# Counts of the first 304 bins of an edge sort taken as differences of summed signs on ScalarE

**Profile.** One profiled execution on the slowest core, in us unless ns is written; L12 is line 12 of the kernel. 1 busy time (PEld: TensorE's weight loads), 2 busy tenths in 40 slices (PEclk: granted clock), 3 DMA queues, 4 the chain that ended last, 5 costly groups with the idle time before them and its releaser, 6 DMA issues. The chain is left out here.

```text
span 10010.0 us, 146301 instructions
## 1 busy us (share of the span) xinstructions
PE 7709.4 (77%) x36512; PEld 5428.8 (54%) x36512; DVE 6209.0 (62%) x15413; ACT 1504.9 (15%) x3731; POOL 5189.2 (52%) x5339
## 2 busy tenths in 40 slices
PE   0009997888878888788878887788888858888899
PEld 0005552333333333688874474477768847777666
DVE  7989996766767777555544454457873334444454
ACT  0001113333300000000001121123330011111121
POOL 0007706666667777677767717726667710000565
PEclk9999998989989999555559968868985556666899
DMA  1018995666656566322224463346764422222465
GB/s 42 13 21 297 323 335 201 229 229 229 229 192 224 213 222 220 97 60 61 60 58 114 118 183 90 94 122 158 178 170 129 127 64 59 56 55 55 127 161 142
DMA packets 1505284, 1440.56 MB, mean 144 GB/s; under 512 B 1092401, under 2 KB 1213170, under 8 KB 1505194
## 3 DMA queue, kind: packets, MB, share of 16 engines
q1 hardware_dynamic: 807210, 1016.75, 30.7%
q10 hardware_dynamic: 527744, 231.26, 8.8%
q0 software_dynamic: 170240, 191.58, 8.4%
HBM read 505.45 MB, written 941.88 MB: 145 GB/s over the span
## 5 line engine op out<-in xcount | busy, mean ns | idle before, releaser
L2247 DVE TENSOR_TENSOR fl_y<-fl_y_ps,fl_by 128x384 f32<-128x384 f32 x2352 | 1174.2, 550 | 679.7 <-PE fl_y_ps L2240 669.2
L2240 PE MATMUL fl_y_ps<-wy,fl_xt 64*128 64x384 f32 x4704 | 1191.6, 561 | 30.3 <-ACT fl_xt L2587 29.3
L1996 POOL DMA_INDIRECT fm_far<-PT,fm_idx x448 | 434.0, 969 | 1477.9 <-DMA fm_feat<-win_feat 1348.7
L1146 POOL DMA_INDIRECT f_far<-T,f_idx x896 | 866.8, 967 | 508.8 <-issue 259.5
L2488 POOL DMA_INDIRECT fl_far<-Y,fl_idx x896 | 866.0, 967 | 492.1 <-issue 252.4
L2491 POOL DMA_INDIRECT fl_near<-Y,fl_rec x896 | 864.1, 964 | 277.1 <-issue 276.2
L2508 PE MATMUL fl_agg_ps<-fl_band_b,fl_near 128*64 128x384 f32 (+2 forms) x2240 | 668.0, 421 | 273.6 <-DMA fl_near<-Y,fl_rec 271.4
L1174 PE MATMUL f_agg_ps<-f_band_m,f_far 128*64 128x256 f32 (+2 forms) x2240 | 639.3, 423 | 255.6 <-DMA f_far<-T,f_idx 215.2
L2508 PE MATMUL fl_agg_ps<-fl_band_f,fl_far 128*64 128x256 f32 (+2 forms) x2240 | 663.9, 433 | 195.5 <-DMA fl_far<-Y,fl_idx 152.6
L2240 PEld LDWEIGHTS fl_y_ps<-wy,fl_xt 64*128 64x128 f32 x4704 | 500.1, 202 | 561.7 <-DVE fl_y L2247 255.0
L2690 PE MATMUL fl_agg_ps<-fl_far,fl_band_f 128*128 128x64 f32 x2240 | 571.6, 426 | 162.7 <-DMA fl_near<-Y,fl_rec 153.4
(11 more groups left out here) (340 smaller groups left out, 14020.0 us busy)
## 6 DMA issues: line engine op xcount, KB each, us to landing
Y<-fl_y SPq DMA_DIRECT2D x112, 4032.0 KB
Y<-y_y SPq DMA_DIRECT2D x56, 4032.0 KB
KV<-ct_qkv ACTq DMA_DIRECT2D x56, 896.0 KB
fl_dst<-win_dst SPq DMA_DIRECT2D x56, 512.0 KB
fq_dst<-win_dst SPq DMA_DIRECT2D x56, 512.0 KB
f_own<-T SPq DMA_DIRECT2D x112, 224.0 KB
f_scale<-dinv_row SPq DMA_DIRECT2D x112, 224.0 KB
UT<-f_ut ACTq DMA_DIRECT2D x56, 448.0 KB
```

Of the source, the lines that this page charges most:

```text
L1146: pool.indirect_dma_start(out=far[h][:, k], out_offset=None, in_=g.T0[:], in_offset=bass.IndirectOffsetOnAxis(ap=idx[h][:, 0, k:k + 1], ax ...
L2240: return nc.tensor.matmul(y_ps[u % banks][:], xt[r0:r1, bass.ts(q % BT, P)], weights[r0:r1, c * YC:(c + 1) * YC], start=True, stop=True)
L2247: return nc.vector.tensor_tensor(y[:, q, part], y_ps[u % banks][:], by[:, part], ALU.add)
```

**Timings so far.**

| | before |
|---|---|
| median of three runs | 10002.9 us (10000.5 to 10012.92) |
| profiled execution | 10011.86 us, span 10010.0 us |
| stretch 0 to 715 us | VectorE busy 633.9 us, ScalarE 3.7 us, TensorE 13.1 us |
| stretch 132.8 to 321.5 us | VectorE busy 188.7 us, ScalarE 0 us, DMA share 0.16 |
| stretch 321.5 to 454 us | VectorE busy 132.3 us, ScalarE 0 us |
| TensorE's granted clock, mean | 1.00 to 715 us, 0.91 to 2790 us, 0.75 after it |

**Reference program.**

```python
dst = jnp.concatenate([edge_index[0], edge_index[1]])
src = jnp.concatenate([edge_index[1], edge_index[0]])
grp = jnp.concatenate([edge_type, edge_type + R])
seg = dst * G + grp
...
xs = x[src]
A = jax.ops.segment_sum(xs, seg, num_segments=N * G).reshape(N, G, E)
h = jnp.einsum('nge,gef->nf', A, weights[l]) + cnt @ biases[l]
```

**Patch.** The counts of bins 0 to 303 move to ScalarE. For a boundary b, the sum over a partition's edges of sign(bin - b + 0.5) is (edges at or above b) minus (edges below b); half the difference of two neighbouring sums is the count of one bin. 305 sums give 304 counts. VectorE makes the biases, then the ranks, then the 88 counts that are left, waits for ScalarE, and takes the differences. The signal to TensorE now comes after the ranks and the differences, where it came before the ranks.

```diff
+    CUT = 304
...
-        counted = sem("counted")
+        counted, halved, signed = sem("counted"), sem("halved"), sem("signed")
+        half, signs, edge = sb("half", [P, ET]), sb("signs", [P, CUT + 1]), sb("edge", [P, RING, ET])
...
+        @block.scalar
+        def _(act):
+            act.wait_ge(halved, 1)
+            for b in range(CUT + 1):
+                if b >= RING:
+                    act.wait_ge(signed, b + 1 - RING)
+                nc.scalar.activation(edge[:, b % RING], bin_f[:], ACT.Sign, bias=half[:, b:b + 1], accum_out=signs[:, b:b + 1]).then_inc(signed, 1)
...
             step(nc.vector.tensor_copy(bin_f[:], bin_i[:]))
-            for b in range(ET):
-                nc.vector.tensor_scalar(spare()[:], bin_f[:], float(b), None, ALU.is_equal, ALU.add, accum_out=cnt[:, b:b + 1]).then_inc(dve, 1)
-            v.wait_ge(dve, c[0]).then_inc(counted, 1)
+            v.wait_ge(made, 2)
+            step(nc.vector.tensor_copy(tile_f[:], tile_i[:]))
+            nc.vector.tensor_scalar(half[:], tile_f[:], -1.0, 0.5, ALU.mult, ALU.add).then_inc(halved, 1)
             for t in range(1, ET):
                 nc.vector.tensor_scalar(spare()[:, 0:t], bin_f[:, 0:t], bin_f[:, t:t + 1], None, ALU.is_equal, ALU.add,
                                         accum_out=rank[:, t:t + 1]).then_inc(dve, 1)
+            for b in range(CUT, ET):
+                nc.vector.tensor_scalar(spare()[:], bin_f[:], float(b), None, ALU.is_equal, ALU.add, accum_out=cnt[:, b:b + 1]).then_inc(dve, 1)
             v.wait_ge(dve, c[0])
-            v.wait_ge(made, 2)
-            step(nc.vector.tensor_copy(tile_f[:], tile_i[:]))
+            v.wait_ge(signed, CUT + 1)
+            step(nc.vector.tensor_tensor(signs[:, 0:CUT], signs[:, 0:CUT], signs[:, 1:CUT + 1], ALU.subtract))
+            step(nc.vector.tensor_scalar(cnt[:, 0:CUT], signs[:, 0:CUT], 0.5, None, ALU.mult))
+            v.wait_ge(dve, c[0]).then_inc(counted, 1)
```

**After the run.** The kernel now needs 1.3% less time.

| | before | after |
|---|---|---|
| median | 10006.8 us (10000.5 to 10012.92, 4 runs) | 9877.9 us (9875.39 to 9879.03, 4 runs) |
| ratio | | 0.9871, 95% interval 0.9854 to 0.9888 |
| profiled execution | 10011.86 us, span 10010.0 us | 9877.43 us, span 9872.7 us |
| start of the offsets, VectorE | 454.45 us | 322.49 us |
| first scatter of the first layer, GpSimd | 732.25 us | 601.38 us |

A forecast was written before the change was run, and what follows sets the result against it. VectorE's edge sort was taken to bound the preparation, and everything later waits for it. Its 321 us section becomes 184.5 us of ScalarE sums + 7 = 191 us, saving 130 us: 9873 us, between 9852 and 9893.

The forecast's parts named there:

- The stage sets the end one for one: Preparation up to 715 us: VectorE alone has much work, later stages wait, so edge-sort savings come off the end in full.
- a shift of TensorE's granted clock in the layers: Later stages: unchanged, but TensorE's granted clock may shift a little when they start earlier; most of the range is for that.
- ScalarE's pace: Edge sort: a signed sum starts every 0.605 us, so 305 take 184.5 us.
- ScalarE ends last, VectorE waits some 10 us: End of edge sort: VectorE's ranks and 88 counts take 175 us, ScalarE's sums 184.5 us, so VectorE waits some 10 us.
- The small terms: Edge sort, around the signed sums: setup, function load, last sum, differences and products, 7 us together.
- The part ahead of the sums: Before the signed sums: tile numbers and biases, about 0.8 us.
- the loading of the function: Around ScalarE's signed sums: loading the function costs up to 1.5 us.
- the end of the sums to the differences: After ScalarE's signed sums: 0.5 us for the last sum to land.
- the differences with their signal: After the last sum: the difference and its halving, 1.1 us.
- the products: The two products with the counts, formerly hidden under the ranks, now on the path: about 3.3 us with weight loads.
- The way to a loss: ScalarE's sums: each paying length, read and handover, 1.2 us times 305 is 366 us, ending at about 10045 us.
- a handover of 0.41 us: Between ScalarE's sums: 0.41 us as in the window counts' dependent steps, but four buffers keep it out of the way.

**Why the prediction was right, and which small terms were off.**

**The main cause.** The kernel is faster because 304 of VectorE's 392 counts now run on ScalarE while VectorE makes the ranks. From the first count (or the making of the biases) to the start of the offsets the section took 321.7 us and takes 189.5 us. With all the same instructions, but VectorE held back until ScalarE was through, the kernel took 10053.5 us, 0.45% more than the kernel before the change (interval 0.29 to 0.62%) and 175.6 us more than the changed kernel, whose median is 9877.9 us. So the signed sums are no cheaper than the counts that they replace; what pays is that they run at the same time.

**The stage sets the end one for one.** The prediction took it that nothing but VectorE's chain holds the sort up and that the layers only start earlier. The offsets begin 132.0 us earlier (454.45 to 322.49 us), the first scatter of the first layer 130.9 us, and the medians differ by 128.9 us. The copies of the edge windows go on until about 318 us in both kernels; they are waited for only at the end of the sort, near 695 us before and 563 us after, and stay off the path. Most of the range was kept for a shift of TensorE's granted clock in the layers, and none showed: its mean there was 0.79 in both profiled executions.

**ScalarE's pace.** It was taken from the same operation in a later stage, 0.49 us from start to start at 256 elements and 0.60 at 384, and came to 0.605 us at 392 elements, 184.5 us for 305. Measured: 0.6048 us, 184.5 us. This was the term that carried the sum, and reading the distance between starts, instead of adding the listed 0.606 and 0.187 us, is what made it right: the two added would have given 242 us. The Trainium skill, page "ScalarE: Activation LUTs", section "What ACT_TABLE_LOAD costs", states 280 ns + 0.833 ns per element for an activation whose bias is read per partition, and about 93 ns of overlap back to back. For 392 elements the first comes to an estimate of 607 ns, and the trace agrees with a median of 606 ns. The section states that overlap for activations; taken off the read of the sum as well, it gives an estimate of 607 ns from start to start (606 + 187 - 2 x 93), beside the 605 ns measured.

**ScalarE ends last, VectorE waits some 10 us.** VectorE waited 10.3 us. That both sides of this balance are real was shown by moving it. With 384 bins on ScalarE the kernel took 9921.8 us, and VectorE waited 97.1 us. With 256 bins it took 9892.1 us, and VectorE ended last. So the best of the cuts lies between 256 and 384; that it is near where the two end together follows from the two paces and was not measured.

**The small terms.** The prediction put about 7 us around the sums; they came to 5.1 us. The part ahead of the sums was 0.8 us, as forecast. The one term that was not there is the loading of the function, taken at up to 1.5 us: after the load at the start of the program (0.80 us, 1.28 us long) the next in the trace is that of the first layer's square root, at 618.3 us. The Trainium skill, same page, section "Table sets: the hidden batching unit", states that cheap functions, of which it names relu, copy, identity and abs, come along in every set as filler. The trace fits that if the sign is one of them: it ran at its full pace behind the sigmoid's set. From the end of the sums to the differences it took 0.2 us instead of 0.5, the differences with their signal 1.0 instead of 1.1, and the products 3.1 instead of 3.3 us.

**The way to a loss.** The prediction named one way to a slower kernel, in which each sum pays its length, its read and a handover of 0.41 us, 1.2 us in all, and put that at 10045 us. Its own terms give about 10055 us: 366 us of sums and the same 7 us around them, in place of 321. With a sum held back until the one before it had landed, it cost 0.747 us and the kernel took 9922.1 us, still faster than before. The read began 0.52 us after its sum had started, ahead of the sum's listed end, and the next sum started 0.03 us after the read had ended (150.54 + 0.19 to 150.76 us). The 0.41 us had been read between two turns of a VectorE loop; inside a turn, a step that needs the one before it starts 0.13 us after that one's end. Why the change of turn takes longer was not tried.

**What is left over.** The forecast was 9873 us and the median 9877.9 us. Nearly 4 of these 5 us are the starting point: the forecast took its 130 us off 10002.9 us, the median of three runs, which a fourth run moved to 10006.8 us. The saving itself is 1.1 us under the forecast. That it comes so close is partly luck, as single executions of the kernel before lie 12 us apart. The profiled spans differ by 137.3 us, 6.4 us more than the 130.9 us at the first scatter. This arises in one later stage: its first output starts 129.2 us earlier (5270.2 to 5141.0 us), that of the next stage 135.4 us earlier (6819.0 to 6683.6 us), with a granted clock of 0.81 before and 0.82 after. Nothing here ties those 6 us to the change.

Some 2 us go the other way, outside the span. A run's time was 1.9 to 2.5 us longer than its span in eight executions of the kernel before, and 4.0 to 4.7 us longer in four of the changed kernel. It was 4.3 to 4.7 us longer in the two other kernels that move 304 bins, and 1.9 to 2.8 us with 256 or 384 bins moved. Why stays open, and differences of so few us are not explained here.

**What to carry to other kernels.**

When one engine works through many independent small instructions beside an idle one, moving a part is worth the overlap, even if the other engine is slower at it (0.605 us against 0.482 us here); measure both paces from start to start of consecutive instructions and put the cut where the two end together. With the numbers here, an estimate: 0.605 x (C + 1) = 132.2 + 0.482 x (392 - C) gives a cut of 295 bins, which would end the sums about 5 us earlier; it was not run. Work that was hidden under what now runs in parallel (the two products, 2.9 us of waiting) comes onto the path and belongs in the sum.

**What the runs showed that was not expected.**

- The listed duration of an instruction is not its cost in time. VectorE's counts are listed at 0.556 us before, 0.544 us after, 0.561 us when ScalarE had finished first and 0.566 us with one sum in flight, and their reads at 0.083, 0.071, 0.089 and 0.093 us, yet they start every 0.480 to 0.482 us in all of them (88 counts after: 42.4 us).
- VectorE and ScalarE read the same tile at the same time for 174 us, and neither slowed: the ranks took 132.0 us beside ScalarE and 132.2 us alone, and the sums started every 0.605 us beside VectorE and every 0.604 us with VectorE waiting (133.4 to 317.1 us in 304 steps).
- The 32 transposes that open the next stage, the same instructions at the same granted clock of 1.00, took 5.9 us before and 6.9 us after. That is nearly all of the 1.1 us between the 132.0 us gained at the offsets and the 130.9 us at the first scatter. Over all six kernels the distance from their first start to their last runs from 5.5 to 6.7 us without following the time of the sort; the cause was not looked for.
